# Context tile of the second cross attention: low probabilities stacked in the same tile, its values computed earlier

### What does this kernel compute?

```python
def _L1_xattn_ref(latents, context, Wq, Wk, Wv, Wo):
    kv_len = q_len + context.shape[1]                  # 256 + 64
    hidden_states = jnp.concatenate([context, latents], axis=1)
    q = (latents @ Wq).reshape(b, q_len, N_KV_HEADS, N_GROUPS, HEAD_DIM)
    k = (hidden_states @ Wk).reshape(b, kv_len, N_KV_HEADS, HEAD_DIM)
    v = (hidden_states @ Wv).reshape(b, kv_len, N_KV_HEADS, HEAD_DIM)
    scores = jnp.einsum('bqhgd,bkhd->bhgqk', q, k) * scale
    attn = jax.nn.softmax(scores.astype(jnp.float32), axis=-1).astype(q.dtype)
    out = jnp.einsum('bhgqk,bkhd->bqhgd', attn, v)
    return out.reshape(b, q_len, N_HEADS * HEAD_DIM) @ Wo
```

### What does the change do?

1. The context tile's probabilities: rows 0 to 63 of the third tile hold the high part as before, rows 64 to 127 now hold the low part (`pth[CTX:]`), where zeros stood. `vh` of that tile holds the high values twice. One pass over 128 rows gives high x high and high x low, a second over 64 rows gives low x high: two passes in place of three.
2. The four memsets of GpSimd and their semaphore are gone; ScalarE copies the context's values twice.
3. The 12 matmuls of the context's values are put into the norm's part of TensorE's program: six ahead of the products of the first row tile, six ahead of the transposes of the second one. ScalarE and VectorE split them first of the three value tiles.
4. The norm n4 uses banks 1 and 2 in place of 0 and 1.

```diff
@@ -1569,14 +1569,16 @@
     vh, vl = sb("vh", [P, len(TILES), D], R), sb("vl", [P, len(TILES), D], R)
     qh, ql = sb("qh", [P, 2, 2 * P], R), sb("ql", [P, 2, 2 * P], R)
     pb = sb("pb", [P, 2, 2, KEYS])
-    pth, ptl = sb("pth", [P, 2, len(TILES), 2 * P], R), sb("ptl", [P, 2, len(TILES), 2 * P], R)
+
+    pth, ptl = sb("pth", [P, 2, len(TILES), 2 * P], R), sb("ptl", [P, 2, 2, 2 * P], R)
     oh, ol = sb("oh", [P, 2, 2 * P], R), sb("ol", [P, 2, 2 * P], R)
     nmax, rsum, rinv = (sb(n, [P, 2, 2]) for n in ("nmax", "rsum", "rinv"))
     QB, SB, TB, TC, OB, YB = (k.ps[0], k.ps[7]), k.ps[1:3], k.ps[3], k.ps[4], k.ps[5], k.ps[6]
 
     OB = [OB] * (STEPS - 1) + [QB[0]]
     XB, KB, VB = k.ps[2], (k.ps[3], k.ps[4], k.ps[5], k.ps[1]), (k.ps[6], k.ps[7], k.ps[0])
-    m = semaphores(k, "x1", "zeroed other own x_ready x_out k_ready k_hi k_lo v_ready v_hi v_lo q_ready q_hi "
+    VALUE_ORDER = (2, 3, 1)
+    m = semaphores(k, "x1", "other own x_ready x_out k_ready k_hi k_lo v_ready v_hi v_lo q_ready q_hi "
                    "q_lo s_ready max_done exp_done inv_done p_done t_ready t_hi t_lo o_ready o_hi o_lo o_used y_done")
     w.used["x1_k"], w.used["x1_v"] = (m.k_ready, L1_GROUPS), (m.v_ready, len(TILES))
     for j in range(NH // QUAD):
@@ -1589,11 +1591,6 @@
 
     def gpsimd(pool):
         norm.inverse_roots(pool)
-
-        nc.gpsimd.memset(f32(pth[:, :, 2]), 0.0)
-        nc.gpsimd.memset(f32(ptl[:, :, 2]), 0.0)
-        nc.gpsimd.memset(f32(vh[:, 2]), 0.0)
-        nc.gpsimd.memset(f32(vl[:, 2]), 0.0).then_inc(m.zeroed, 1)
         for p in range(STEPS):
 
             if p:
@@ -1618,13 +1615,15 @@
 
     def value(act, t):
         n = TILES[t][1]
-        act.wait_ge(m.zeroed, 1)
-        act.wait_ge(m.v_ready, t + 1)
+        act.wait_ge(m.v_ready, VALUE_ORDER[t])
+        if n == CTX:
+            nc.scalar.activation(vh[CTX:, t], VB[t][0:CTX, :], ACT.Copy)
         nc.scalar.activation(vh[0:n, t], VB[t][0:n, :], ACT.Copy).then_inc(m.v_hi, 1)
 
     def scalar(act):
-        for t in range(NT):
-            norm.high(act, t)
+        norm.high(act, 0)
+        norm.high(act, 1)
+        value(act, 2)
         value(act, 0)
         value(act, 1)
         act.wait_ge(m.x_ready, 1)
@@ -1635,7 +1634,6 @@
             nc.scalar.activation(kh[:, g], KB[g][:, 0:KEYS], ACT.Copy, scale=scale).then_inc(m.k_hi, 1)
 
         keys(0)
-        value(act, 2)
         for g in range(1, L1_GROUPS):
             keys(g)
         query_high(act, 0)
@@ -1685,13 +1683,13 @@
 
         def value(t):
             n = TILES[t][1]
-            dve.wait_ge(m.v_hi, t + 1)
+            dve.wait_ge(m.v_hi, VALUE_ORDER[t])
             nc.vector.tensor_tensor(vl[0:n, t], VB[t][0:n, :], f32(vh[0:n, t]), ALU.subtract).then_inc(m.v_lo, 1)
 
+        value(2)
         value(0)
         value(1)
         keys(0)
-        value(2)
         for g in range(1, L1_GROUPS):
             keys(g)
         query_low(dve, 0)
@@ -1715,7 +1713,7 @@
                 nc.vector.tensor_tensor(ptl[:, i % 2, 0:2], TB[:].rearrange("p (t n) -> p t n", t=2),
                                         f32(pth[:, i % 2, 0:2]), ALU.subtract).then_inc(m.t_lo, 1)
                 dve.wait_ge(m.t_hi, 2 * i + 2)
-                nc.vector.tensor_tensor(ptl[0:CTX, i % 2, 2], TC[0:CTX, 0:2 * P], f32(pth[0:CTX, i % 2, 2]),
+                nc.vector.tensor_tensor(pth[CTX:, i % 2, 2], TC[0:CTX, 0:2 * P], f32(pth[0:CTX, i % 2, 2]),
                                         ALU.subtract).then_inc(m.t_lo, 1)
             if p >= 2:
                 i = p - 2
@@ -1776,8 +1774,12 @@
             pe.wait_ge(m.t_lo, 2 * (p + 1))
             if 0 < p < STEPS - 1:
                 pe.wait_ge(m.o_lo, p)
-            products(nc, OB[p][:, 0:2 * P], [(vh[:, t, cols], vl[:, t, cols], pth[:, p % 2, t], ptl[:, p % 2, t])
-                                          for t in range(len(TILES))]).then_inc(m.o_ready, 1)
+            out = OB[p][:, 0:2 * P]
+            products(nc, out, [(vh[:, t, cols], vl[:, t, cols], pth[:, p % 2, t], ptl[:, p % 2, t])
+                               for t in range(2)], stop=False)
+
+            nc.tensor.matmul(out, vh[:, 2, cols], pth[:, p % 2, 2], start=False, stop=False)
+            nc.tensor.matmul(out, vl[0:CTX, 2, cols], pth[0:CTX, p % 2, 2], start=False, stop=True).then_inc(m.o_ready, 1)
 
         def project(p):
             pe.wait_ge(m.o_lo, p + 1)
@@ -1789,12 +1791,18 @@
                                 start=p == 0 and h == 0, stop=p == STEPS - 1 and h == 1)
             last.then_inc(m.o_used, 1)
 
+        def context_values(kts):
+            return products(nc, VB[2][0:CTX, :], [(k.xh[:, kt, S:], k.xl[:, kt, S:], *values[kt]) for kt in kts],
+                            start=kts[0] == 0, stop=kts[-1] == KT - 1)
+
         def transpose_next():
+            context_values(range(2, KT)).then_inc(m.v_ready, 1)
             norm.transpose(pe, 1)
 
         values = [w.parts("x1_v", kt) for kt in range(KT)]
         norm.transpose(pe, 0)
         w.wait(pe, "x1_v")
+        context_values(range(2))
         norm.products(pe, 0, VB[0][:], values, transpose_next).then_inc(m.v_ready, 1)
         norm.products(pe, 1, VB[1][:], values).then_inc(m.v_ready, 1)
         pe.wait_ge(m.own, 1)
@@ -1802,8 +1810,6 @@
             last = nc.tensor.transpose(XB[:, c * P:(c + 1) * P], k.own[:, 0, c * P:(c + 1) * P], k.ident[:])
         last.then_inc(m.x_ready, 1)
         keys(0)
-        products(nc, VB[2][0:CTX, :], [(k.xh[:, kt, S:], k.xl[:, kt, S:], *values[kt]) for kt in range(KT)]).then_inc(
-            m.v_ready, 1)
         for g in range(1, L1_GROUPS):
             keys(g)
         pe.wait_ge(m.x_out, 1)
@@ -1904,7 +1910,7 @@
                     f0, n3.rows_done = mixture(own, k, "f0", a, f0_inputs, x0, n2, k.acc, NT,
                                                (k.ps[0:2], k.ps[2], k.ps[7], k.ps[3:5]), False, ["a1_q0", "a1_q1"])
             counted(ctx)
-            n4 = Norm(ctx, k, "n4", k.acc, NT, k.ps[0:2])
+            n4 = Norm(ctx, k, "n4", k.acc, NT, k.ps[1:3])
             with ExitStack() as own:
                 a1, n4.rows_done = l1_self_attention(own, k, a, f0, n3)
         counted(ctx)
```

### Where does the old version spend its time?

The page is one execution under the profiler, slowest core; times in us unless marked ns, Lnnn a source line. Parts: engine busy times, 40 slices in busy tenths (PEclk is TensorE's granted clock), DMA queues, the critical chain, the costliest instruction groups (busy, mean ns, idle before and its releaser), DMA issues.

```text
span 532.2 us, 8486 instructions; the slowest of 8 cores (526.3 to 532.2 us)
## 1 busy us (share of the span) xinstructions
PE 470.2 (88%) x2982; PEld 393.0 (74%) x2982; DVE 278.2 (52%) x609; ACT 289.8 (54%) x793; POOL 316.4 (59%) x281
## 2 busy tenths in 40 slices
PE   2779998899999975669998999999879999999964
PEld 2757665677777744449997999988657999999843
DVE  1278725465555564662467564656544354454524
ACT  2488714655555551223685667576802476566630
POOL 1088945565555592730396787877921196665961
PEclk9599999999999997969998999999999999999986
DMA  7994110894444453000046424233340264441000
GB/s 180 336 250 123 45 75 0 276 347 170 158 158 159 155 202 118 0 0 1 2 142 254 159 81 159 89 150 128 120 148 1 80 217 180 159 163 76 2 0 20
DMA packets 12825, 67.60 MB, mean 127 GB/s; under 512 B 2672, under 2 KB 3184, under 8 KB 5232
## 3 DMA queue, kind: packets, MB, share of 16 engines
q1 hardware_dynamic: 12784, 67.06, 37.4%
HBM read 66.80 MB, written 0.26 MB: 126 GB/s over the span
## 4 chain that ended last, share of the span: by engine, by line
PE 66%; DVE 13%; ACT 7%; POOL 6%; issue 5%; DMA 3%; SPq 1%; POOLq 0%; ACTq 0%; DVEq 0%
PE bank L54 42%; PE bank L1748 5%; POOL w_low L164 4%; PE bank L803 2%; ACT w_high L150 2%; PE bank L795 2%; PE bank L1770 2%; DMA w_raw<-in_a_wq 2%; DVE a_ol L1426 1%; DMA w_raw<-in_x_wq 1%; PE bank L623 1%; PE bank L258 1%; PE bank L608 1%; PE bank L264 1%; PE bank L259 1%
## 5 line engine op out<-in xcount | busy, mean ns | idle before, releaser
L164 POOL TENSOR_TENSOR w_low<-w_raw,w_high 128x512 fp32r<-128x512 f32 x159 | 204.0, 1306 | 44.1 <-ACT w_high L150 44.1
L150 ACT ACTIVATE w_high<-w_raw 128x512 fp32r<-128x512 f32 x152 | 87.0, 631 | 7.5 <-DMA w_raw<-in_a_wq 5.1
L54 PE MATMUL bank<-xT_high,w_high 128*128 128x256 f32 (+1 forms) x176 | 51.5, 293 | 4.2 <-DVE w_low L167 4.1
L1298 POOL TENSOR_TENSOR a_pb<-a_pb,a_rinv 128x512 f32<-128x512 f32 (+1 forms) x32 | 25.8, 827 | 42.8 <-DVE a_rinv L1413 42.7
L54 PE MATMUL bank<-xT_high,w_low 128*128 128x256 f32 (+1 forms) x176 | 50.9, 289 | 0.0
L54 PE MATMUL bank<-xT_low,w_high 128*128 128x256 f32 (+1 forms) x176 | 50.9, 289 | 0.0
L1602 POOL TENSOR_TENSOR x_pb<-x_pb,x_rinv 128x640 f32<-128x640 f32 x16 | 20.1, 1254 | 37.5 <-DVE x_rinv L1711 37.5
L1351 ACT ACTIVATE a_pb<-bank,a_nmax 128x256 f32<-128x256 f32 x64 | 26.4, 417 | 25.7 <-DVE a_nmax L1405 24.5
L54 PEld LDWEIGHTS bank<-xT_high,w_high 128*128 128x128 f32 x176 | 34.2, 194 | 5.3 <-DVE w_low L167 4.4
L54 PE MATMUL bank<-w_high,a_oh 128*128 128x512 f32 x72 | 30.8, 427 | 6.7 <-DVE a_ol L1427 5.9
L54 PEld LDWEIGHTS bank<-xT_low,w_high 128*128 128x128 f32 x176 | 34.3, 195 | 0.1
(11 more groups left out here) (280 smaller groups left out, 1352.9 us busy)
## 6 DMA issues: line engine op xcount, KB each, us to landing
w_raw<-in_x_wq SPq DMA_DIRECT2D x16, 1024.0 KB, 6.0
w_raw<-in_x_wo SPq DMA_DIRECT2D x16, 1024.0 KB, 5.4
w_raw<-in_a_wo SPq DMA_DIRECT2D x9, 1024.0 KB, 4.9
w_raw<-in_a_wq SPq DMA_DIRECT2D x8, 1024.0 KB, 6.2
w_raw<-in_x_wk SPq DMA_DIRECT2D x3, 1024.0 KB, 17.4
w_raw<-in_x_wv SPq DMA_DIRECT2D x3, 1024.0 KB, 4.9
w_raw<-in_f_w SPq DMA_DIRECT2D x2, 1024.0 KB, 5.7
w_raw<-in_a_wk SPq DMA_DIRECT2D x1, 1024.0 KB, 4.9
```

What stands on the lines that cost most here:

```text
L54: last = nc.tensor.matmul(out, lhsT, rhs, start=start and i == 0, stop=stop and i == len(passes) - 1, skip_group_check=cover)
L150: self.nc.scalar.activation(self.high[:, slot, c], raw, ACT.Copy).then_inc(self.m.high_act, 1)
L164: self.nc.gpsimd.tensor_tensor(self.low[:, slot, c], raw, f32(self.high[:, slot, c]), ALU.subtract).then_inc(self.m.low_pool, 1)
L1298: last = nc.gpsimd.tensor_tensor(pv, pv, rinv[:, p % 2, :, q:q + 1].to_broadcast([P, 2, S - q * P]), ALU.mult)
```

### How long did it take before?

| | before |
|---|---|
| time, median of 3 | 534.26 us |
| time of the profiled execution | 533.95 us |
| its span, slowest core (core 1) | 532.2 us |
| spans of the eight cores | 526.3 to 532.2 us |
| TensorE busy over the span | 470.2 us (88%) |
| granted clock, slowest core | 0.955 |
| 395 to 417 us (norm, values, keys): TensorE busy, clock | 19.86 of 22.00 us, 1.00 |
| 417 to 495 us (steps of two heads): TensorE, ScalarE, GpSimd busy | 78.00, 50.31, 50.15 of 78.00 us, clock 1.00 |
| 508 to 532 us (last mixture and norm): TensorE busy, clock | 11.60 of 24.00 us, 0.72 |

### Did it help?

Run time stayed within half a per cent, up by 0.42%.

| | before | after |
|---|---|---|
| time, median of 20 runs each | 533.4 us | 535.41 us |
| after to before | | 1.0042, 95% interval 1.003 to 1.0055 |
| span of the profiled execution, slowest core | 532.2 us | 536.1 us |
| TensorE busy | 470.2 us, 2982 matmuls | 476.3 us, 2966 matmuls |

A forecast was written before the change was run, and what follows sets the result against it. TensorE was taken to set the time where the change acts, with ScalarE and GpSimd having slack in the steps. Norm 2.2 us plus steps 1.8 us made 4.0 us off 534.3, so 530.3 us, range 528.8 to 532.6.

The forecast's parts named there:

- the norm part: Norm and values: context matmuls moved forward remove TensorE's idle time of 0.84 plus 1.31 us and a few tenths, 2.2 us.
- the 16 steps: Attention steps: sixteen values products lose one matmul of 0.12 us each, 15 count, so 1.8 us comes off.
- The side claim: Norm: if the normalisation stayed slow, 2.8 us of moved matmuls would fill nearly the same waits, for about the same gain.
- The memsets as the cause of the slow normalisation: Norm, second tile: GpSimd's memsets make VectorE's normalisation take 2.11 us, not 0.55; without them it is done 1.5 us earlier.
- The rival that the clock would fall in the denser steps: Steps, 78 us: denser start makes the chip grant 0.9, adding 8.7 us, time 539 us; no separate chance given.

### Why was the prediction wrong?

The main cause: the change replaced three passes of 128 rows by one of 128 and one of 64, and TensorE does not hide a weight load (the load of a matmul's stationary operand) where the row count of its matmuls changes. Each step of two heads paid two such loads, 0.19 us each, and saved one pass of 0.12 us. The 16 steps went from 90.4 to 94.1 us. With the second pass widened to 128 rows, the other half zero, they took 88.5 us and the kernel 530.1 us, a ratio to before of 0.9924 (0.9887 to 0.9961). With the kernel before and only one of its three passes cut to 64 rows, they took 96.05 us; with all three cut, 96.1 us.

The prediction added 2.2 us from the norm part and 1.8 us from the 16 steps, one matmul of 0.12 us saved in each of 15, and came to 530.3 us. The step that failed is the second: "Sixteen products lose one each; one of them lies in a wait at the end, so 15 count: 1.8 us". It counted matmuls, at the pace at which equal matmuls follow each other, and took the 64-row pass for another of the same price. It had a gain where the stretch lost 3.76 us, and named no rival in which the short pass was dearer. Where both passes are full the term is right: 90.38 - 88.52 = 1.86 us. Whether one of the sixteen was lost in a wait these figures don't tell: 1.86 us is 0.116 us for each of 16 or 0.124 for each of 15.

That the kernel before paid nothing of this kind was no evidence either way: its only matmuls with fewer than 128 rows were four of one row. Its context values use 64 *columns* of the array (128\*64 in the views), and that costs nothing. In the trace of after, where six of them follow a full matmul:

```profile
403.33 0.40 PE L259 MATMUL bank<-w_low,xT_high 128*128 128x512 f32 x1
403.33 0.13 PEld L54 LDWEIGHTS bank<-w_high,xT_high 128*64 128x64 f32 x1
403.56 0.40 PE L54 MATMUL bank<-w_high,xT_high 128*64 128x512 f32 x1
```

The load starts with the full matmul ahead of it, 0.23 us before its own, and the six take 1.39 us, 0.23 each, as full ones do. The Trainium skill, TensorEngine Tiling (Array Packing), section Key Properties, says that changing the tiling mode, and not just the tile, drains TensorE. The same page of the Trainium skill, section Available Configurations, lists modes of 64 rows beside the full array, and one of 128 rows and 64 columns. For rows the traces agree: 0.19 us at each change, none between short passes. At the change to 64 columns they show no pause; whether these matmuls ran in another mode, no row tells.

The norm: the prediction took 2.2 us from TensorE's idle time of 0.84 and 1.31 us, which the context's matmuls were to fill. The mechanism held and the size was 0.4 us too small: 19.2 us became 16.56, in which TensorE is never idle. Half of the 0.4 us is the row of four transposes, 0.66 us in the chain of before, where it follows a wait, and 0.44 us in that of after; where the rest lies is open. The side claim, that the gain would be about the same if the normalisation stayed slow, held too: with only the values moved and the memsets kept, the normalisation took 2.12 us on six of the eight cores and the stretch 16.56 us on all, and that kernel took 531.92 us, a ratio of 0.9954 (0.9938 to 0.997).

The memsets as the cause of the slow normalisation: with them it took 1.18 to 2.12 us, without them 0.55 us on all eight cores of the changed kernel and of the one with the wider pass. The prediction read this rightly, and with the values moved it was worth nothing, since the matmuls cover it. With the values in their old place it would have been worth its length: in the kernel with three short passes, on four cores with a normalisation 0.93 us shorter, the norm part was 0.93 us shorter too.

The rival that the clock would fall in the denser steps did not come: the granted clock is 1.00 there in before and after. But the clock has a part in the tail, from the last copy of the attention output to the end, which the prediction left out. Timelines of the last mixture on core 0, the end of its first product and then the last matmuls of the kernel; first before:

```profile
514.07 0.55 PE L258 MATMUL bank<-w_high,xT_high 128*128 128x512 f32 x1
514.46 0.40 PE L259 MATMUL bank<-w_low,xT_high 128*128 128x512 f32 x1
514.70 1.09 PE L264 MATMUL bank<-w_high,xT_low 128*128 128x512 f32 x4
...
520.14 0.40 PE L54 MATMUL bank<-f_ul,f_hth 128*128 128x512 f32 x1
520.37 0.40 PE L54 MATMUL bank<-f_uh,f_htl 128*128 128x512 f32 x1
```

Then the same matmuls in after:

```profile
516.42 0.63 PE L258 MATMUL bank<-w_high,xT_high 128*128 128x512 f32 x1
516.84 0.63 PE L259 MATMUL bank<-w_low,xT_high 128*128 128x512 f32 x1
517.27 1.55 PE L264 MATMUL bank<-w_high,xT_low 128*128 128x512 f32 x4
...
523.58 0.63 PE L54 MATMUL bank<-f_ul,f_hth 128*128 128x512 f32 x1
524.00 0.63 PE L54 MATMUL bank<-f_uh,f_htl 128*128 128x512 f32 x1
```

On this core TensorE had been idle for 4.27 us before and 4.18 us after, and both traces then show a granted clock of 0.50, the level of 1.2 GHz, with 0.43 us from matmul to matmul. In before the clock is back at 1.00 from 514.70 us, with 0.24 us from 514.46 to 514.70, and the last matmuls are 0.23 us apart; in after it is still 0.43 us from 516.84 to 517.27 and 0.42 us between the last matmuls, at 0.50 again. The two places cost 0.68 us each, and with 0.14 us at a matmul between them they are 1.5 of the 1.55 us that this core's tail grew.

The tails come in two lengths in every kernel but after, 23.9 to 24.5 and 25.1 to 25.6 us. The short one was seen on four cores before, none after, five with the wider second pass, two with only the values moved, five with one short pass and one with three. Why all eight cores had the long one after the change is not settled; one execution of each was profiled, and the slowest core had the long one before too.

The sum: -2.6 + 3.76 is +1.2 us, shown on all eight cores. Measured were about +2.2 us (ratio 1.0042). The tail could bring up to 1.5 us on a core that goes from the short to the long one; that it brought the missing 1.0 us is not shown.

### What carries over to other kernels?

Price a matmul that is taken out by what its neighbours do: here two full passes (0.24 us) were cheaper than a full one and one of half the rows between full ones (0.62 us with the late load behind it), and zeros in the unused rows cost TensorE nothing. If short passes are needed, put them side by side, so that the change of row count is paid once in and once out. Move independent matmuls into a wait before working on the wait: here the moved matmuls won the whole 2.6 us, and the faster normalisation under them nothing.

### What did the runs show of the hardware?

- A load of TensorE's weights (0.19 us) hid under the matmul ahead of it between passes of equal row count, 128 or 64: they started 0.12 us apart. From 128 to 64 rows and from 64 to 128 the load came 0.31 to 0.32 us behind the load ahead of it and not 0.12, which cost 0.19 us each. From 128 to 64 columns it stayed hidden, and matmuls of 512 columns of moving data kept their 0.23 us.
- This pause is no idle time in the profile: the steps of after show TensorE as good as always busy. This is the windows view (the stretch, its length, busy time and count of TensorE's matmuls, its weight loads, VectorE, ScalarE, GpSimd, then the granted clock, the DMA share and GB/s):

```profile
416.60:510.80 94.20, 94.11 (x663) 85.86 (x662) 45.53 (x112) 58.76 (x161) 60.12 (x48) 1.00 0.34 124
```

It is seen in the distance between starts, and in a load that starts with its matmul and not ahead of it.
- Beside four GpSimd memsets of 128x512 f32, 0.52 to 0.80 us each, a VectorE `tensor_scalar` on 128x512 f32 took 2.11 us on most cores, 1.64 on one and 1.18 on five, and 0.55 us without them. The memsets started 0.08 to 0.09 us ahead of it in each case; why it took less on some cores is open.
- A granted clock of 0.50 (1.2 GHz) put matmuls of 512 columns 0.43 us apart, one of 1.00 (2.4 GHz) 0.23 us.
